# Two attention layers and two mixtures of experts on 8 cores: the loads, constants and low parts of the opening rearranged, with new orders of work

## The chip, the cores and the metric

The kernel runs on one Trainium2 chip, on 8 cores. Every core computes 2 of the 16 sequences, and the cores exchange nothing. The time is device microseconds of the slowest core. Three runs of the kernel before took 286.77, 287.14 and 289.25 us: the median is 287.14 us.

## The reference, cut to what matters

The input is (16, 256, 128) in float32. A core holds 2 sequences of 256 tokens with 128 features. Four blocks follow each other:

```python
# L0_attn: 16 heads of 8, with a learned term for the distance
q, k, v = proj(Wq, bq), proj(Wk, bk), proj(Wv, bv)
dist = clip(arange(L)[None] - arange(L)[:, None], -64, 8) + 64
attn = softmax((q k^T + einsum('bhld,lrd->bhlr', q, dist_emb[dist])) * scale)
out = (attn v) Wo^T + bo
# L0_ffn: mixture of 8 experts, F = 512, top 2, silu
n = layer_norm(x); x = x + n + (n @ mix_w + mix_b); n = layer_norm(x, g2, be2)
probs = softmax(n @ router_w); combine = top 2 of probs
out = x + sum_e combine_e * (silu(n @ w1[e] + b1[e]) @ w2[e] + b2[e])
# L1_attn: 16 heads, no distance term; L1_ffn: an attention, layer norms,
# then 8 experts with the exact gelu, top 2 with a second softmax
```

Each block works on a layer norm of its input, and the results of an attention and of a mixture are added to the tokens. In the program L0_attn and the mixture of L0_ffn read the same tokens and run beside each other, and so do L1_attn, the attention of L1_ffn and the mixture that follows it.

## The kernel before

**The tiles.** Tokens of a sequence are two tiles of 128 (T = 2), and features are the 128 columns. There are 6 attentions on a core (`WEIGHTS_OF`, `SEQUENCE_OF`): 0 and 1 are L0_attn of the two sequences, 2 to 5 the two attentions of layer 1. There are 4 mixtures, numbered 0 to 3: two of layer 0, two of layer 1.

**The order.** Each engine runs a list of steps, written out by hand in `ORDER` (L78 to L169): `scores.5` is the step "scores" number 5. An engine does its steps in the order of its list. Every step waits for the semaphores that it needs, and what stands behind a waiting step waits too. SyncE issues all loads first, one after the other (L454 to L468), and then its own list.

**Opening of a sequence (L0).** VectorE takes the variance of the tokens (`var_x`, L1181), GpSimd the inverse root (`root`, L518), VectorE normalises (`norm_x`, L1191). A second norm of the result is the mixture's input (`var_n1`, `norm_n1`). TensorE transposes the normalised tokens with the identity `eye`, a part of the block `const` (`turn_x`, L840), ScalarE copies them out of PSUM (`take_x`, L639). TensorE then projects q and k (`project`, L854), a pair of head groups at a time: `q.0` and `q.1` belong to attention 0, `q.2` and `q.3` to attention 1. The weights wq and wk stand in HBM in four copies side by side (256 KB each).

**High and low parts.** q and k are kept as a rounded high part and what is left, the low part. ScalarE writes the high parts (`take_high`, L651) and then, for 32 of the 128 partitions, the full values into a tile `full` (`take_full`, L659). GpSimd subtracts (`low_parts`, L556). After `take_full` ScalarE gives the PSUM bank `small` free (L672). `small` is one bank that many steps share: a step of TensorE that writes it first waits until the reader of the step before has counted up `small_read` (`open_bank`, L834).

**Spread and scores.** `spread.n` (L863) multiplies q by a 0/1 matrix, and VectorE masks the result with `rmask` (`mask_spread`, L1220). GpSimd masks q by head (`mask`, L533). `scores.i` (L879) then adds the products with the keys, the two far distances and the near distances (L905, L912, L918) in PSUM; the first needs all four masked spreads. VectorE takes block maxima (`partial_max`, L1230), TensorE turns them (`turn_max`), VectorE takes the last maximum (`minus_max`), GpSimd spreads it (`spread_max`, L548), TensorE subtracts (`subtract`, L950), and ScalarE takes the exponential (`exp`, L719). `values` multiplies by v.

**Mixture.** `gain_n1` on GpSimd and `take_n1` on ScalarE feed `mix`, then `turn_hid`, `logits`, the router's small steps on VectorE, and per expert two `up` steps (L1042), `hidden` and `tanh` on ScalarE, `silu` on VectorE, two `down` steps (L1064) and `add` on VectorE. The weights w1 and w2 of a layer are 2 MB each and one load each (L445). `half_b1` on GpSimd waits for router0_loaded.

**Layer 1.** q and k of attentions 2 to 5 (`qk`, `high`, `low`) go through HBM and back to be laid out by head: SyncE's `put` and `copies` (L471, L476), then `most`, `maxima` and `score`. These are the waits of TensorE behind the middle of the span.

Waits that the change touches stand in TensorE's loop:

```python
if what == "turn_x":
    if i == 0: pe.wait_ge(const_loaded, counts[const_loaded])     # L1086
elif what in ("q", "k"):
    if i == 0: pe.wait_ge(attn0_loaded, counts[attn0_loaded])     # L1094; 6 loads
elif what == "spread":
    if i == 0: pe.wait_ge(spread_ready, 1); pe.wait_ge(rel_loaded, counts[rel_loaded])
```

## Time and profile before

| | |
|---|---|
| median of 3 runs | 287.14 us |
| the profiled execution | 288.87 us |
| its span, slowest core (3) | 287.1 us |
| spans of the 8 cores | 281.9 to 287.1 us |
| mean granted clock of the cores | 0.973 to 0.986 |
| TensorE busy | 256.9 us (90%) |
| VectorE busy | 187.4 us (65%) |
| ScalarE busy | 165.5 us (58%) |
| GpSimd busy | 70.7 us (25%) |
| read from HBM | 14.64 MB |

The profile is of one execution, and of its slowest core. The span is from the first to the last instruction; the execution's own time is 1.8 us longer. The granted clock is the share of full speed that TensorE was given: 1.0 is 2.4 GHz and 0.5 is 1.2 GHz, and a stretch with a value between had both. A TensorE that is "busy" at the low clock does less in the same time. An engine's wait ends with a releaser, which stands in brackets in the timeline.

### The profile page before, as it was taken

To read this page: it belongs to the slowest core of one execution; us is meant where nothing else is said; L and a number is where in the kernel's file an instruction comes from. 1 tells how busy PE (TensorE), PEld (TensorE's weight loads), DVE (VectorE), ACT (ScalarE), POOL (GpSimd) and SP (SyncE) were. 2 spreads that over 40 slices of the span, in tenths; PEclk is the share of its full clock that TensorE was granted. 3 is DMA by queue.
4 is the path that set the end of the run, shared out by engine and by line. 5 is a ranking of instruction groups with operands and counts; after the bars stand their busy time and mean duration, and the time that the engine had idled before them with its cause. 6 is when DMAs were issued, how large, how long until landed. Compare 5 with 4: busy or idle time off the path is not lost.

```text
span 287.1 us, 6193 instructions; the slowest of 8 cores (281.9 to 287.1 us)
## 1 busy us (share of the span) xinstructions
PE 256.9 (90%) x2344; PEld 213.8 (74%) x2344; DVE 187.4 (65%) x458; ACT 165.5 (58%) x324; POOL 70.7 (25%) x74
## 2 busy tenths in 40 slices
PE   0759799999999899998999999979989999999991
PEld 0548677778888799796888686757777776889991
DVE  3266984998788958687899876459859313462214
ACT  2360156675657236768454769894324999995140
POOL 4388657553016330415000002310000002000000
PEclk9986799999999999999999999999979999999998
DMA  6999698000000000015400000411510000000000
GB/s 144 237 297 279 122 278 242 11 0 2 0 2 1 2 0 2 0 75 165 128 4 21 2 0 21 162 24 75 108 23 0 21 2 2 0 2 18 2 0 21
DMA packets 13661, 17.93 MB, mean 62 GB/s; under 512 B 2352, under 2 KB 8512, under 8 KB 13632
## 3 DMA queue, kind: packets, MB, share of 16 engines
q1 hardware_dynamic: 13632, 17.53, 22.4%
q8 instruction: 19, 0.31, 0.4%
q14 instruction: 10, 0.08, 0.1%
HBM read 14.64 MB, written 2.36 MB: 59 GB/s over the span
## 4 chain that ended last, share of the span: by engine, by line
PE 57%; DVE 14%; DMA 10%; ACT 7%; issue 4%; SPq 4%; POOL 1%; DVEq 0%; ACTq 0%; POOLq 0%
PE down_bank L1078 8%; PE value_bank L1078 8%; PE up_bank L1060 8%; PE score L1060 6%; DMA qs<-by_head 5%; PE score L918 4%; SPq L483 3%; DMA by_head<-halves 3%; PE small L851 3%; PE value_bank L980 2%; PE score L1014 2%; DVE pm L1234 2%; PE score L1028 2%; DMA wo<-in_L_attn_Wo 2%; ACT probs L730 2%
## 5 line engine op out<-in xcount | busy, mean ns | idle before, releaser
L730 ACT ACTIVATE probs<-score 128x1024 f32<-128x1024 f32 x48 | 47.4, 1023 | 15.7 <-PE score L954 11.8
L1060 PE MATMUL up_bank<-hidT,w 128*128 128x256 f32 x176 | 47.4, 392 | 0.5 <-ACT half_up L705 0.4
L522 POOL TENSOR_TENSOR rstd<-ve,half 128x2 f32<-128x2 f32 x12 | 8.7, 723 | 146.0 <-DVE ve L1189 145.9
L1274 DVE TENSOR_REDUCE most<-score 128x4 f32<-128x1024 f32 x32 | 38.1, 1221 | 10.0 <-PE score L1014 8.7
L705 ACT ACTIVATE half_up<-up_bank,half_b 128x256 f32<-128x256 f32 x64 | 26.9, 473 | 26.3 <-PE up_bank L1060 25.6
L1078 PE MATMUL value_bank<-w,hT 128*128 128x128 f32 x256 | 34.2, 282 | 1.1 <-DVEq L1377 1.1
L1060 PEld LDWEIGHTS up_bank<-hidT,w 128*128 128x128 f32 x176 | 30.5, 191 | 5.5 <-ACT half_up L705 1.3
L1078 PEld LDWEIGHTS value_bank<-w,hT 128*128 128x128 f32 x256 | 32.1, 196 | 3.0 <-issue 1.5
L1078 PE MATMUL down_bank<-w,hT 128*128 128x128 f32 x256 | 32.9, 278 | 1.2 <-DVE nm L1247 0.7
L1078 PEld LDWEIGHTS down_bank<-w,hT 128*128 128x128 f32 x256 | 30.6, 192 | 3.4 <-issue 2.1
L551 POOL TENSOR_TENSOR shift<-nm,const 16x512 fp32r<-16x512 f32 x16 | 17.8, 1111 | 49.2 <-DVE nm L1247 48.8
L1353 DVE SCALAR_TENSOR_TENSOR hT<-tanh_up,half_up 128x512 f32<-128x512 f32 x32 | 23.4, 733 | 2.7 <-ACT tanh_up L713 1.5
L918 PE MATMUL score<-qx,toep 128*128 128x128 f32 x168 | 24.5, 290 | 0.0
L1234 DVE TRANSPOSE_TENSOR_REDUCE pm<-score 128x16 f32<-128x512 f32 x32 | 21.8, 701 | 3.1 <-PE score L918 2.1
L918 PEld LDWEIGHTS score<-qx,toep 128*128 128x128 f32 x168 | 22.8, 207 | 0.0
L707 ACT ACTIVATE hT<-score,b 128x256 f32<-128x256 f32 x40 | 16.0, 481 | 11.1 <-PE score L1060 10.9
L713 ACT ACTIVATE tanh_up<-half_up 128x512 f32<-128x512 f32 x32 | 20.2, 632 | 0.9
L1060 PE MATMUL score<-hidT,w 128*128 128x256 f32 x80 | 18.8, 382 | 0.0
L707 ACT ACTIVATE hT<-up_bank,b 128x256 f32<-128x256 f32 x24 | 10.0, 470 | 15.1 <-PE up_bank L1060 15.1
L980 PE MATMUL value_bank<-probs,vz 128*32 128x128 f32 x512 | 17.3, 276 | 0.2 <-ACT probs L730 0.2
L1060 PEld LDWEIGHTS score<-hidT,w 128*128 128x128 f32 x80 | 14.5, 190 | 2.0 <-ACT hT L707 0.3
L905 PE MATMUL score<-qm,ks 128*128 128x256 f32 x64 | 15.8, 329 | 0.2 <-ACT probs L730 0.2
(167 smaller groups left out, 410.5 us busy)
## 6 DMA issues: line engine op xcount, KB each, us to landing
w<-in_L_ffn_w SPq DMA_DIRECT2D x1, 2048.0 KB, 13.1
w<-in_L_ffn_We SPq DMA_DIRECT2D x1, 2048.0 KB, 11.5
by_head<-halves SPq DMA_DIRECT2D x4, 512.0 KB, 3.1
ks<-by_head SPq DMA_DIRECT2D x12, 128.0 KB, 3.2
qs<-by_head SPq DMA_DIRECT2D x12, 128.0 KB, 3.5
rows<-in_rows SPq DMA_DIRECT2D x1, 768.0 KB, 7.2
qs<-mostT SPq DMA_DIRECT2D x4, 128.0 KB, 2.7
const<-in_const SPq DMA_DIRECT2D x1, 492.0 KB, 6.5
```

What stands on the lines that cost most here:

```text
L551: pool.tensor_tensor(shift[0:16, k % 2, :, :], nm[:, k % 2, :].unsqueeze(1).broadcast_to((16, 16, 32)), const[0:16, EYE16:EYE16 + 16].unsq ...
L705: last = act.activation(half_up[:, i % 2, ft % 2, :], src, ACT.Identity, scale=0.5, bias=half_b1[:, at])
L707: last = act.activation(hT[:, e % HIDDEN, ft, :], src, ACT.Gelu, bias=b1[:, 1, at])
L713: act.activation(tanh_up[:, i % 2, :, :], half_up[:, i % 2, :, :], ACT.Tanh).then_inc(tanh_done.sem, 1)
L730: act.activation(probs[:, x % KEPT, :], src[:, :], ACT.Exp, scale=SCALE).then_inc(probs_ready.sem, 1)
L918: last = pe.matmul(view[:, :, m * RHO:(m + 1) * RHO], toep[:, at:at + P], qx[:, s // T % 2, :, l0:l0 + RHO], start=False, stop=True, skip_ ...
L980: last = pe.matmul(values_out[GD * n:GD * (n + 1), 0:P], vz[:, att % 2, kb, u, PAIR * (z % G) + e, :], p[:, at:at + P], start=u == kb == 0 ...
L1060: last = pe.matmul(hidden_bank(i)[:, (ft % 2) * L:(ft % 2 + 1) * L], w1[:, layer_of(f), e, ft * P:(ft + 1) * P], hidT[:, f % B, :], start= ...
L1078: last = pe.matmul(down_out[place][:, t * D:(t + 1) * D], hT[:, e % HIDDEN, ft, t * P:(t + 1) * P], w2[:, layer_of(f), e, ft, :], start=ft ...
L1234: last = v.tensor_reduce(pm[:, k % 2, kb * 16:(kb + 1) * 16], score_of(("scores", k))[:, kb * UH * U:(kb + 1) * UH * U].rearrange("p (b c) ...
L1274: v.tensor_reduce(most[:, att % 2, :, PAIR * jp:PAIR * jp + PAIR, g].rearrange("p t e -> p e t"), score_of(("most", m)).rearrange("p (e t ...
L1353: v.scalar_tensor_tensor(hT[:, e % HIDDEN, 2 * pair:2 * pair + 2, :], tanh_up[:, i % 2, :, :], 1.0, half_up[:, i % 2, :, :], ALU.add, ALU. ...
```

## The change

- The identity `eye` (64 KB) and the spreading matrix (128 KB, only the 64 rows that are not zero) are tiles and loads of their own, `rmask` is 16 columns that are read repeatedly instead of 256, and `const` shrinks from 492 KB to 52 KB. Gains and biases of q and k become one small block `cols`.
- ScalarE issues six loads ahead of its list (eye, wk, cols, spread, wv, const), SyncE the rest. Most loads have a semaphore of their own. The rows are split in 5 and 7, w1 and w2 of each layer in halves of 4 experts, and wo of L0 follows later.
- wq and wk of L0 come from HBM once (64 KB each) and are repeated on the chip: `copy_wq` on ScalarE, `copy_wk` on GpSimd.
- The low parts of q and k of L0 are written by VectorE straight from PSUM: bank + bias - high part, two instructions a pair, steps `q_low` and `k_low`. The steps `full_q` and `full_k` of ScalarE and `q_low`, `k_low` of GpSimd are gone. The bank `small` is now given free by VectorE.
- GpSimd sets three more tiles to zero at the start (spread, b2, gT, together 1024 columns), and b2 and gT become 128 partitions high. SyncE waits for those ahead of the load of b2.
- The lists of all engines but SyncE's are new. A function `fill`, which would issue matmuls without use, is there, but no list calls it: TensorE is left idle where it waits.

```diff
-EYE = 0
-RMASK = EYE + P
-HMASK = RMASK + L
+RMASK = 0
+HMASK = RMASK + RHO
 EYE16 = HMASK + GH
 LOWER = EYE16 + 16
-SPREAD = LOWER + E * E
-MARK = SPREAD + GH * P
+MARK = LOWER + E * E
 NCONST = MARK + G
+
+
+BQ, BK, BQK, GAIN = 0, G, 2 * G, 2 * G + 2
+NCOLS = GAIN + len(GAINS)
+FIRST_ROWS = 5
+EARLY = E // 2
 
...
-        turn_x.0 turn_n1.0 q.0 k.0 k.1 q.1 v.0 spread.0 spread.1 spread.2 spread.3 mix.0 scores.0 scores.1 spread.4
-        scores.2 scores.3 turn_max.0 spread.5 spread.6 subtract.0 turn_max.1 spread.7 scores.4 scores.5 turn_x.1
-        subtract.1 q.2 turn_max.2 scores.6 scores.7 q.3 values.0 turn_max.3 subtract.2 k.2 turn_values.0 scores.8
-        subtract.3 v.1 scores.9 spread.8 scores.10 turn_max.4 scores.11 turn_hid.0 values.1 logits.0 turn_max.5
-        subtract.4 up.0 k.3 scores.12 up.1 subtract.5 scores.13 up.2 scores.14 scores.15 turn_max.6 spread.9 up.3 down.0
-        turn_gates.0 down.1 b2.0 up.4 values.2 spread.10 up.5 turn_max.7 down.2 up.6 down.3 down.4 up.7 down.5 spread.11
...
+        turn_x.0 q.0 k.0 turn_n1.0 k.1 q.1 spread.0 spread.1 mix.0 spread.2 spread.3 v.0 scores.0 scores.1
+        turn_x.1 scores.2 v.1 turn_max.0 scores.3 q.2 subtract.0 q.3 scores.4 turn_max.1 scores.5 turn_hid.0 subtract.1
+        logits.0 up.0 turn_max.2 k.2 scores.6 up.1 values.0 up.2 scores.7 spread.4 up.3 down.0 down.1 up.4 spread.5
+        subtract.2 down.2 spread.6 up.5 turn_max.3 down.3 spread.7 up.6 turn_values.0 subtract.3 scores.8 up.7 scores.9
+        scores.10 up.8 turn_max.4 k.3 values.1 up.9 turn_values.1 subtract.4 spread.8 scores.11 down.4 spread.9 down.5
+        down.6 spread.10 scores.12 turn_max.5 scores.13 turn_gates.0 up.10 subtract.5 turn_max.6 b2.0 up.11 scores.14
+        scores.15 up.12 spread.11 subtract.6 turn_max.7 down.7 down.8 down.9 values.2 spread.12 scores.16 spread.13
+        subtract.7 scores.17 turn_values.2 down.10 spread.14 down.11 turn_max.8 scores.18 values.3 spread.15 subtract.8
+        scores.19 turn_values.3 turn_n1.1 up.13 scores.20 up.14 turn_max.9 turn_ao.0 scores.21 mix.1 down.12 down.13
...
-        take_x.0 high_q.0 full_q.0 high_k.0 high_k.1 high_q.1 take_n1.0 full_q.1 full_k.0 full_k.1 exp.0 take_x.1 exp.1
...
+        copy_wq.0 take_x.0 high_q.0 high_k.0 take_n1.0 high_k.1 high_q.1 take_x.1 high_q.2 exp.0 high_q.3 take_hid.0
+        exp.1 router_exp.0 hidden.0 tanh.0 high_k.2 hidden.1 tanh.1 take_values.0 hidden.2 tanh.2 hidden.3 tanh.3
+        hidden.4 exp.2 tanh.4 hidden.5 tanh.5 hidden.6 exp.3 tanh.6 hidden.7 tanh.7 hidden.8 tanh.8 high_k.3
+        take_values.1 hidden.9 exp.4 tanh.9 take_gates.0 hidden.10 exp.5 tanh.10 hidden.11 tanh.11 hidden.12 exp.6
...
-        var_x.0 norm_x.0 var_n1.0 norm_n1.0 bias0.0 var_x.1 take_v.0 mask_spread.0 mask_spread.1 mask_spread.2
-        mask_spread.3 add_mix.0 partial_max.0 partial_max.1 mask_spread.4 partial_max.2 minus_max.0 mask_spread.5
-        partial_max.3 mask_spread.6 minus_max.1 norm_x.1 mask_spread.7 var_x1.0 partial_max.4 partial_max.5 norm_x1.0
...
+        var_x.0 norm_x.0 var_n1.0 norm_n1.0 bias0.0 q_low.0 k_low.0 var_x.1 mask_spread.0 mask_spread.1 add_mix.0
+        k_low.1 mask_spread.2 mask_spread.3 take_v.0 norm_x.1 q_low.1 partial_max.0 partial_max.1 var_n1.1 minus_max.0
+        take_v.1 partial_max.2 norm_n1.1 bias0.1 q_low.2 var_x1.0 partial_max.3 norm_x1.0 minus_max.1 q_low.3
+        partial_max.4 partial_max.5 take_logits.0 minus_max.2 router.0 compare.0 silu.0 choose.0 k_low.2 silu.1 silu.2
+        mask_spread.4 partial_max.6 partial_max.7 silu.3 mask_spread.5 add.0 mask_spread.6 silu.4 minus_max.3 add.1
...
-        root.0 root.1 spread_copy.0 far.0 q_low.0 mask.0 gain_n1.0 k_low.0 q_low.1 mask.1 place.0 k_low.1 shift.0
-        half_b1.0 root.2 mask.2 shift.1 root.3 shift.2 q_low.2 mask.3 shift.3 q_low.3 k_low.2 root.4 shift.4 mask.4
...
+        root.0 copy_wk.0 spread_copy.0 root.1 far.0 gain_n1.0 mask.0 mask.1 half_b1.0 root.2 place.0 root.3 shift.0
+        mask.2 root.4 shift.1 shift.2 mask.3 shift.3 shift.4 mask.4 shift.5 shift.6 clear.2 mask.5 shift.7 shift.8
...
             load(sp, x0_loaded, X[:, 0:T, :], x[:, 0:T, :])
-            load(sp, const_loaded, const[:, :], a["const"])
-            load_attention(sp, attn0_loaded, 0)
+            load(sp, wq_loaded, wq_once[:, :, :].rearrange("p g c -> p (g c)"), a["L0_attn_Wq"])
+            load(sp, mix_loaded, mixw[:, :], a["L0_ffn_mix_w"])
+            load(sp, rows_loaded, rows[:, 0:FIRST_ROWS, :], a["rows"][0:FIRST_ROWS].partition_broadcast(P))
             load(sp, rel_loaded, far[:, :], a["far"])
             load(sp, rel_loaded, toep[:, :], a["toep"])
-            load(sp, gains_loaded, gains[:, :], a["gains"])
-            load(sp, rows_loaded, rows[:, :, :], a["rows"].partition_broadcast(P))
             load(sp, x1_loaded, X[:, T:, :], x[:, T:, :])
-            load(sp, router0_loaded, mixw[:, :], a["L0_ffn_mix_w"])
-            load_router(sp, router0_loaded, 0)
-            load_experts(sp, 0)
-            load_attention(sp, loaded1, 2)
-            load_attention(sp, loaded1, 1)
-            load_router(sp, loaded1, 1)
-            load_experts(sp, 1)
+            load(sp, router0_loaded, rw[:, 0, :], a["L0_ffn_router_w"])
+            load(sp, router0_loaded, b1[:, 0, :], a["L0_ffn_b1"])
+            load_experts(sp, 0, 0, 0)
+            sp.wait_ge(pads_ready, 2)
+            load(sp, router0_loaded, b2[0:E, 0, :], a["L0_ffn_b2"])
+            load_experts(sp, 0, 1, 0)
+            load_experts(sp, 0, 0, 1)
+            load(sp, wo_loaded, wo[:, 0, :], a["L0_attn_Wo"])
+            load_experts(sp, 0, 1, 1)
+            for n in (2, 1):
+                name = ATTN[n]
+                load(sp, loaded1, wqk[:, n - 1, 0, :], a[f"{name}_Wq"])
+                load(sp, loaded1, wqk[:, n - 1, 1, :], a[f"{name}_Wk"])
+                load(sp, loaded1, wv[:, n, :], a[f"{name}_Wv"])
+                load(sp, loaded1, wo[:, n, :], a[f"{name}_Wo"])
+            load(sp, more_rows_loaded, rows[:, FIRST_ROWS:, :], a["rows"][FIRST_ROWS:].partition_broadcast(P))
+            load(sp, loaded1, rw[:, 1, :], a["L1_ffn_Wr"])
+            load(sp, loaded1, b1[:, 1, :], a["L1_ffn_be1"])
+            load(sp, loaded1, b2[0:E, 1, :], a["L1_ffn_be2"])
+            for half in range(2):
+                for which in range(2):
+                    load_experts(sp, 1, which, half)
...
+            load(act, eye_loaded, eye[:, :], a["eye"])
+            load(act, wk_loaded, wk_once[:, :, :].rearrange("p g c -> p (g c)"), a["L0_attn_Wk"])
+            load(act, cols_loaded, cols[:, :], a["cols"])
+            load(act, spread_loaded, spread_once[:, :], a["spread"])
+            load(act, wv_loaded, wv[:, 0, :], a["L0_attn_Wv"])
+            load(act, const_loaded, const[:, :], a["const"])
...
+                elif what == "copy_wq":
+                    act.wait_ge(wq_loaded, counts[wq_loaded])
+                    act.activation(wq[:, :, :].rearrange("p g (h c) -> p g h c", h=GH),
+                                   wq_once[:, :, :].unsqueeze(2).broadcast_to((P, G, GH, GD)), ACT.Copy).then_inc(wq_ready, 1)
...
+            pool.memset(spread[:, :, :].bitcast(f32), 0.0).then_inc(zero_ready, 1)
+            pool.memset(b2[:, :, :], 0.0).then_inc(pads_ready, 1)
+            pool.memset(gT[:, :], 0.0).then_inc(pads_ready, 1)
+            pool.wait_ge(zero_ready, 1)
+            pool.wait_ge(vp_ready, 2)
+            pool.wait_ge(pads_ready, 2)
...
+            def copy_wk():
+
+                pool.wait_ge(wk_loaded, counts[wk_loaded])
+                pool.tensor_copy(wk[:, :, :].rearrange("p g (h c) -> p g h c", h=GH),
+                                 wk_once[:, :, :].unsqueeze(2).broadcast_to((P, G, GH, GD))).then_inc(wk_ready, 1)
+                pool.wait_ge(wk_ready, 1)
...
+                if e % EARLY == 0 and pair == 0:
+                    loaded = up_loaded[layer_of(f)][e // EARLY]
+                    pe.wait_ge(loaded, counts[loaded])
                 if e == 0 and pair == 0:
...
-            pe.wait_ge(shift_ready, 1)
-            pe.wait_ge(vp_ready, 2)
+            begun = set()
             for what, i in work("tensor"):
-                if what == "turn_x":
-                    if i == 0:
-                        pe.wait_ge(const_loaded, counts[const_loaded])
+                begun.add((what, i))
+                if what == "fill":
+                    if ("scores", 3) not in begun:
+                        fill(i, score[1][:, 512:512 + P])
+                    else:
+                        pe.wait_ge(k_split.sem, k_split.at(0, 2))
+                        fill(i, up_bank[:, 0:P])
+                elif what == "turn_x":
+                    if i == 0:
+                        pe.wait_ge(eye_loaded, counts[eye_loaded])
                     elif i == B:
 
                         pe.wait_ge(loaded1, counts[loaded1])
...
                 elif what in ("q", "k"):
                     att, pair = divmod(i, 2)
                     if i == 0:
-                        pe.wait_ge(attn0_loaded, counts[attn0_loaded])
+                        pe.wait_ge(wq_ready if what == "q" else wk_ready, 1)
...
-                v.tensor_tensor(qx[:, i % 2, 2 * n:2 * n + 2, :],
-                                spread_bank(i, n)[:, :].rearrange("p (h l) -> p h l", h=2),
-                                rmask.unsqueeze(1).broadcast_to((P, 2, L)), ALU.mult).then_inc(qx_out.sem, 1)
+                v.tensor_tensor(qx[:, i % 2, 2 * n:2 * n + 2, :].rearrange("p h (m r) -> p (h m) r", r=RHO),
+                                spread_bank(i, n)[:, :].rearrange("p (c r) -> p c r", r=RHO),
+                                rmask, ALU.mult).then_inc(qx_out.sem, 1)
                 v.wait_ge(qx_out.sem, qx_out.at(i, n + 1))
                 if spread_bank(i, n) is small:
+                    close()
+
+            def low_parts(what, i):
+
+                att, pair = divmod(i, 2)
+                parts, bias, lo, taken, split = {"q": (qs, bq, GD, q_taken, q_split), "k": (ks, bk, 2 * GD, k_taken, k_split)}[what]
+                bank, rows_ = projected(att, what, pair), slice(lo, lo + GD)
+                v.wait_ge(taken.sem, taken.at(att, pair + 1))
+                for g in (2 * pair, 2 * pair + 1):
+                    own = parts[rows_, att % 2, g, :]
+                    last = v.scalar_tensor_tensor(own, bank[rows_, (g % 2) * L:(g % 2 + 1) * L], bias[rows_, g:g + 1],
+                                                  own.bitcast(f32), ALU.add, ALU.subtract)
+                last.then_inc(split.sem, 1)
+                v.wait_ge(split.sem, split.at(att, pair + 1))
+                if bank is small:
                     close()
...
```

## Rows read from the trace of the kernel before

**Rows 1.** By stretch: length, busy PE PEld DVE ACT POOL, granted clock, DMA share, GB/s.

```profile
14.91:20.00 5.09, 2.77 (x12) 2.05 (x11) 2.86 (x8) 3.79 (x9) 3.92 (x5) 0.91 0.94 302
20.00:26.20 6.20, 5.39 (x23) 4.59 (x23) 3.61 (x6) 0.82 (x2) 5.98 (x4) 0.52 1.00 303
26.20:32.80 6.60, 4.94 (x33) 3.68 (x31) 5.77 (x12) 1.02 (x1) 4.33 (x8) 1.00 0.62 158
32.80:35.60 2.80, 2.78 (x13) 2.79 (x14) 2.77 (x3) 0.00 (x0) 2.30 (x2) 0.50 0.79 139
```

**Rows 2.** The same for two stretches of 40 us behind the opening.

```profile
60.00:100.00 40.00, 38.20 (x312) 33.26 (x310) 34.42 (x70) 22.71 (x46) 14.46 (x12) 1.00 0.01 1
180.00:220.00 40.00, 35.54 (x325) 28.01 (x324) 27.87 (x63) 21.22 (x46) 3.09 (x4) 0.96 0.25 65
```

**Rows 3.** Waits of TensorE from 0 to 60 us: total, times, longest.

```profile
PE small L843 <- DMA const<-in_const: 8.0, 1, 8.0
```

**Rows 4.** Timeline 0 to 12 us: start, us, engine, line, operation, [idle before <- releaser].

```profile
0.74 0.45 SPq L420 DMA_DIRECT2D X<-in_L_attn_hidden_states  x1
...
1.81 0.95 POOL L512 MEMSET vp<- 128x1024 f32 x1
...
3.36 0.49 DVE L1184 BATCH_NORM_STATS2 stats<-X 128x6 f32<-128x128 f32 x2 [3.36 <-DMA X<-in_L_attn_hidden_states]
...
4.53 0.69 POOL L522 TENSOR_TENSOR rstd<-ve,half 128x2 f32<-128x2 f32 x1 [1.51 <-DVE ve L1189]
...
5.25 0.60 DVE L1196 TENSOR_SCALAR xn<-X,mv,rstd 128x128 f32<-128x128 f32 x2 [0.88 <-POOL rstd L522]
...
7.92 0.67 POOL L611 CAST spread<-const 128x512 fp32r<-128x512 f32 x1 [0.18 <-DMA const<-in_const]
...
8.04 0.66 PE L843 MATMUL small<-const,xn 128*128 128x128 f32 x2 [8.04 <-DMA const<-in_const]
...
8.74 0.38 ACT L643 ACTIVATE xT<-small 128x256 f32<-128x256 f32 x1 [6.50 <-PE small L843]
...
10.05 1.35 PEld L859 LDWEIGHTS score<-xT,wq 128*128 128x128 f32 x4 [0.48 <-DMA wo<-in_L_attn_Wo]
10.05 2.07 PE L859 MATMUL score<-xT,wq 128*128 128x256 f32 x4
```

**Rows 5.** Timeline 13 to 39 us, same columns.

```profile
13.75 0.43 DVE L1179 TENSOR_TENSOR res<-X,rows 128x256 f32<-128x256 f32 x1 [5.08 <-DMA rows<-in_rows]
...
19.55 0.77 PE L875 MATMUL small<-qs,spread 128*128 128x256 f32 x2 [0.80 <-DVEq L1173]
...
23.93 0.77 PE L905 MATMUL score<-qm,ks 128*128 128x256 f32 x2
...
31.74 1.02 ACT L730 ACTIVATE probs<-score 128x1024 f32<-128x1024 f32 x1 [9.77 <-PE score L954]
...
32.18 1.89 POOL L541 TENSOR_TENSOR qm<-qs,const 128x1024 fp32r<-128x1024 f32 x1
...
32.57 2.70 DVE L1196 TENSOR_SCALAR xn<-X,mv,rstd 128x128 f32<-128x128 f32 x2 [0.17 <-issue]
...
36.88 0.72 PE L954 MATMUL score<-shift,ones 128*128 128x512 f32 x2
...
37.74 1.10 PE L859 MATMUL small<-xT,wq 128*128 128x256 f32 x4
```

**Rows 6.** One line each: ns min/median/max of one, first and last start.

```profile
L1294 DVE SCALAR_TENSOR_TENSOR halves<-small,bqk,halves x4: 473/474/476, 130.9 to 197.0; 128x256 fp32r<-128x256 f32 x4
...
L1223 DVE TENSOR_TENSOR qx<-small,const x14: 669/683/691, 20.4 to 85.4; 128x512 f32<-128x512 f32 x14
...
L668 ACT ACTIVATE full<-small,bq x4: 450/459/469, 39.7 to 43.1; 32x256 f32<-32x256 f32 x4
...
L563 POOL TENSOR_TENSOR qs<-full,qs x4: 1257/1260/1268, 14.1 to 45.4; 32x512 fp32r<-32x512 f32 x4
...
L656 ACT ACTIVATE qs<-small,bq x4: 468/472/477, 38.9 to 42.3; 128x256 fp32r<-128x256 f32 x4
```

488 lines of the change are left out of this document (233 added, 255 removed).

## The prediction, made before the changed kernel was run

> **What bounds the kernel now.** I read the busy time by stretch first. From 60 to 100 us TensorE is busy 38.20 of 40 us; from 180 to 220 us, where the later attentions wait for copies through HBM, 35.54 of 40 [rows 2]. So behind the opening the time is TensorE's own work in TensorE's own order, and an edit of the opening can win only what TensorE loses there. It loses in three ways. First, it does nothing until 8.04 us, and that one wait, 8.0 us, is for the block of constants [rows 3]. Second, it has holes: it is busy 2.77 of the 5.09 us from 14.91, and 4.94 of the 6.60 us from 26.20. Third, behind each of these two sparse stretches its granted clock stands at 0.52 and 0.50, the 1.2 GHz level, for 6.2 and 2.8 us [rows 1]. The price of the low level: the same projection (four instructions on 128x256) takes 2.07 us at 10.05 and 1.10 us at 37.74, at the high one [rows 4, 5].
>
> The timeline says what ended those waits: the landing of the constants at 8.0, of wo at 10.05 (q.0 waits for a semaphore on which six loads count), of all twelve rows at 13.75 [rows 4, 5]. From 26.2 on another engine is full: VectorE is busy 5.77 of 6.60 and 2.77 of 2.80 us [rows 1]. The change puts work on exactly that engine.
>
> **The change, step by step.** Times are those of the profiled span.
>
> *Start.* X lands at 3.36 and the normalised tokens are written at 5.85; only the identity is missing [rows 4]. In the change it is 64 KB, the first load of ScalarE's queue, and const, 492 KB before, is 52 KB. turn_x.0 goes from 8.04 to 5.9. GpSimd gets three more memsets, together 1024 columns: 0.95 us by the row of that width, against the 1.51 us for which it idles ahead of the first root [rows 4]. Six loads issued by ScalarE at 0.45 us each (SyncE's issue) are 2.7 us, then the table load and copy_wq. copy_wq is 512 columns where the copy of 256 took 0.38 us, so under 0.8 [rows 4]. I place its end at 5.7, 1.3 us before it is needed. If it were 2 us later, q.0 would be 0.7 late. copy_wk and the copy of spread on GpSimd are 0.67 each [rows 4] and lie between roots 0 and 1. They end at about 6.6, and root 1 comes at about 7 (5.85 and the 1.17 us that lie between X and root 0). The loads up to the rows were 2.28 MB, landed at 13.75 after an issue at 0.74: 175 KB per us. At that rate the 955 KB that now precede bias0 are there by 6.5 to 7.5, and it asks for them at 8.7; half_b1 asks at 17 for a b2 behind some 2.4 MB, there at about 14.5. Both are hidden, with over 1 us and over 2 us to spare.
>
> The rate says that the link is full and not the queue. The Trainium skill says it too (DMA: Bandwidth & Descriptors, "Issuing engines are not separate DMA queues"): loads issued by several engines run on the same 16 engines and interleave, so a second queue saves only issue time. By that rule the identity delays X by its own 64 KB, and the start would be 0.3 to 0.4 us less early than in my sum.
>
> *Projections.* With the transposes at 0.66 and the copy at 0.38 us [rows 4], q.0 starts at 7.0 instead of 10.05. Four projections, three at the low level and one at the high, with turn_n1 between them, take about 7.2 us (they overlap a little). spread.0 starts at 14.2 instead of 19.55 [rows 5], 5.3 us earlier.
>
> *Low parts.* The change removes 16 activations of 0.459 us (7.3 us of ScalarE) and 8 GpSimd subtractions of 1.26 us (10.1 us) and adds 16 operations to VectorE. No row has this operation on 32 partitions. The nearest is the same operation, adding a bias to PSUM and subtracting, at 128x256: 0.473 us [rows 6]. Bounds: 0.34 us (half the row of 512 columns, 0.683) and 0.69. I take 0.473, so 0.95 per pair and 7.6 us in all (5.4 to 11). With two high parts at 0.472 each ahead of it [rows 6], q_low.0 ends at 11.0 and k_low.0 at 12.8, both before spread.0, so the first pair is free. The rest stand in VectorE's queue ahead of work on which TensorE waits.
>
> *To the first scores.* From spread.0 VectorE has mask_spread.0 and .1 (0.683 each), the two adds of the mixture behind mix.0 (0.43 each), k_low.1 (0.95), mask_spread.2 and .3. With the first spread at its low level price of 0.77 and mix.0 at twice that [rows 5, 6], the last mask ends at about 20.1. scores.0 starts at 20.2 instead of 23.93 [rows 5]: 3.7 earlier, 1.6 of the lead being spent on the low part and on the mixture's place. Reading 16 repeated columns instead of 256 costs the mask nothing in my sum; the element count is the same.
>
> *To the first exponential.* TensorE has turn_x.1, v.1 and q.2 here in place of spread.4 to .6 and turn_max.1: nearly equal work. VectorE has take_v.0, norm_x.1, q_low.1 and var_n1.1 more and three masks less. I come to 28.8 for exp.0, against 31.74 [rows 5]: 2.9 earlier.
>
> *To subtract.1.* This is where I expect the giving back. q.3 needs the small bank, which is now closed by VectorE's q_low.2, behind take_v.1, partial_max.2, norm_n1.1 and bias0.1; before, ScalarE closed it. mask.2 on GpSimd starts at about 27.5, as norm_n1.1 does. In the profile two normalisations beside such a mask (1.89 us) last 2.70 us, against 0.60 alone [rows 4, 5]. That puts q_low.2's end at 31.4 and leaves TensorE idle for 2.6 us. subtract.1 comes at 36.3 against 36.88, but with 1.0 us more of TensorE's work behind it (v.1, q.2, q.3, turn_hid.0, less four spreads): a lead of 1.6. Without the collision it is 3.1, and with scores.0 at the high level 1 us more. I take 2.5.
>
> *Behind it.* up.0 starts at 38 instead of behind 52 and needs only the first half of w1, there by 12 to 14 us, so TensorE has work that needs neither masks nor maxima. Each of its pieces has ScalarE's and VectorE's share behind it, so this changes order and not sum: 0. At 180 to 220 us, 4.5 us are idle [rows 2]. The new order has qk.5 some ten steps earlier, so that the last copies land earlier relative to most.24. The bounds are 0 and 4.5; I take 1. The last steps (down.63, turn_ao.5, o.5) are as before: 0.
>
> Sum: 2.5 + 1 = 3.5 us. The profiled run is 288.87 (span 287.1), 1.7 above the median of 287.14, so it would give 285.4, and the median gives **283.6**.
>
> **The rivals.**
> *Nothing gained.* VectorE is the bound between 20 and 50 us, and the low parts cost up to 0.69 us each. Then the last 2.5 us of the lead go too, and the median is 285.5 to 287.5. For: VectorE is full from 26.2 to 35.6 [rows 1]. Against: GpSimd is rid of 10.1 us with which VectorE collides, and the router's work moves earlier. That the loads do not come earlier at all ends here too. Chance 0.27.
>
> *More gained.* The new order also closes the idle time at 180 to 220 us, 4.5 us, besides an opening without the collision (4): 279 to 280.5. For: the waits are there in the rows. Against: the copies' own chain is untouched. Chance 0.11.
>
> *Slower, by the clock.* The spreads, mixture and scores from 14.2 to 37 us are about 15.5 us of work at the high level. Nothing fills TensorE's holes there. In the profile, stretches busy for 54% and 75% are followed by the low level [rows 1], and 14.2 to 20.2 would be of that kind, the 2.6 us hole another. If all of it ran at 1.2 GHz, by the ratio 2.07 to 1.10 it would take 13.5 us more, of which my sum has 3 already and about 5 fall into holes: 5.5 us more than summed; with the ups behind it at the low level for some us, up to 8. Median 289.5 to 291.5. It decides once the extra low time passes 3.5 us. Against it: at the low level a queue of ready work forms, TensorE is busy throughout, and that is what preceded each rise (the projections from 10.05). The Trainium skill (TensorE: Matmul & The Clock Gate, "What's actually happening") states the same two levels and that idleness brings the low one; by it, leaving TensorE idle where it waits is the dangerous part of this change. Chance 0.12.
>
> **How the numbers follow.** About 1% (2.9 us) is what a measurement can tell from no change. The forecast, a gain of 2 to 5 us (282 to 285), has 0.50, and 0.43 of it lies beyond 2.9 us. Faster: 0.43 + 0.11 = 0.54. Same: 0.07 + 0.27 = 0.34. Slower: 0.12. The range from 280.2 to 288.0 leaves out half of the third case and the slower one.
>
> **What would show it.** turn_x.0 near 6 and q.0 near 7; spread.0 near 14, scores.0 near 20, exp.0 near 29; a low part near 0.47 us; TensorE waiting for VectorE at q.3; low clock only behind holes; the idle time at 180 to 220 us down by about 1 us. The forecast is wrong if VectorE's share of 20 to 50 us is no longer near full, if the low level lasts past 37 us, or if TensorE's idle time behind 60 us moves by more than 2 us either way.

## The result and the profile after

The change takes 285.21 us in the median of 20 runs (282.29 to 316.08); the kernel before took 287.72 us on the same chip (286.45 to 314.85, 20 runs). The ratio is 0.9892, with a 95% interval of 0.9868 to 0.9916: 3.1 us less. The highest runs belong to a second, disturbed state of the chip and stand in no comparison. Forecast were 283.6 us against 287.14, a gain of 3.5 us, and a range of 280.2 to 288.0.

The slowest core's time moves by a few tenths from run to run, so I compare by a second number too: the mean of the eight cores' spans, here called the **mean core**. For the kernel before it was 284.6 and 284.8 us in two later groups of runs, for the change 280.7 (standard error 0.1). The profiled runs agree: 284.4 and 280.4. The gain by this number is 4.0 us. By an estimate it may be some 0.5 us too large: the spans of the cores weren't kept for the kernel before in the group in which the change ran, and there its slowest core took 287.96 us in the mean, against 288.30 and 288.85 in the two later groups. So a difference under 0.5 us between the change and a later run is not a finding.

The profile after is of core 0, the slowest (282.3 us; the run took 284.13). The cores' view shows spans from 278.3 to 282.3 and clocks from 0.961 to 0.985.

```profile
core 0: 282.3 us, clock 0.961
...
core 6: 278.3 us, clock 0.979
```

By stretch, the columns of [rows 1]; the first four stretches end where the named waits of TensorE begin or end, the last two answer to [rows 2]:

```profile
core 0: us, PE busy (x) PEld busy (x) DVE busy (x) ACT busy (x) POOL busy (x), PEclk, DMA share, GB/s
11.30:17.50 6.20, 3.16 (x19) 2.58 (x17) 5.44 (x12) 2.86 (x7) 5.43 (x5) 1.00 1.01 299
17.50:27.00 9.50, 8.18 (x45) 7.74 (x45) 7.74 (x22) 0.38 (x1) 3.97 (x7) 0.64 1.02 295
27.00:31.83 4.83, 1.57 (x6) 1.03 (x7) 4.49 (x8) 1.75 (x3) 2.77 (x2) 0.96 0.85 257
31.83:35.60 3.77, 3.77 (x17) 3.39 (x18) 2.58 (x10) 0.84 (x2) 0.69 (x1) 0.60 1.05 266
60.00:100.00 40.00, 39.22 (x362) 35.34 (x360) 31.39 (x63) 18.73 (x35) 15.68 (x13) 1.00 0.01 2
180.00:220.00 40.00, 36.96 (x269) 29.44 (x270) 27.78 (x58) 21.46 (x45) 2.05 (x3) 0.87 0.16 49
```

The opening has the same shape as before: a sparse stretch and then a low clock, twice. TensorE is busy 3.16 of 6.20 us, and the granted clock behind it is 0.64; then busy 1.57 of 4.83 us, and 0.60 behind it. From 60 to 100 us TensorE is busy 39.22 us instead of 38.20, and from 180 to 220 us 36.96 instead of 35.54, at a clock of 0.87 instead of 0.96 [rows 2]. The first of these holds on every core. The second is a matter of which core one looks at: in the mean over the eight cores TensorE is busy 36.84 us of this stretch before and 36.87 after.

The timeline of the opening, core 0 (columns as in [rows 4]):

```profile
3.63 0.49 DVE L1205 BATCH_NORM_STATS2 stats<-X 128x6 f32<-128x128 f32 x2 [3.63 <-DMA X<-in_L_attn_hidden_states]
...
5.54 0.97 DVE L1217 TENSOR_SCALAR xn<-X,mv,rstd 128x128 f32<-128x128 f32 x2 [0.90 <-POOL rstd L714]
5.57 0.61 POOL L728 COPY wk<-wk_once 128x512 f32<-128x512 f32 x1
...
6.66 0.66 PE L839 MATMUL small<-eye,xn 128*128 128x128 f32 x2 [6.66 <-DVE xn L1217]
...
7.82 0.61 POOL L801 CAST spread<-spread_once 64x512 fp32r<-64x512 f32 x1 [1.65 <-DMA spread_once<-in_spread]
...
7.88 2.05 PE L855 MATMUL score<-xT,wq 128*128 128x256 f32 x4 [0.56 <-ACT xT L521]
8.51 0.69 POOL L714 TENSOR_TENSOR rstd<-ve,half 128x2 f32<-128x2 f32 x1
9.24 1.20 DVE L1217 TENSOR_SCALAR n<-xn,mv,rstd 128x128 f32<-128x128 f32 x2 [1.68 <-POOL rstd L714]
...
11.26 0.87 DVE L1259 SCALAR_TENSOR_TENSOR qs<-score,cols,qs 32x256 fp32r<-32x256 f32 x2
...
12.95 0.59 PE L871 MATMUL small<-qs,spread 128*128 128x256 f32 x2
...
16.20 0.68 PE L847 MATMUL small<-mixw,n1T 128*128 128x128 f32 x4 [2.43 <-DVEq L1194]
17.65 0.66 PE L871 MATMUL small<-qs,spread 128*128 128x256 f32 x2 [0.76 <-DVEq L1194]
...
20.70 0.77 PE L902 MATMUL score<-qm,ks 128*128 128x256 f32 x2
...
27.77 2.16 DVE L1217 TENSOR_SCALAR n<-xn,mv,rstd 128x128 f32<-128x128 f32 x2
27.95 1.89 POOL L740 TENSOR_TENSOR qm<-qs,const 128x1024 fp32r<-128x1024 f32 x1
...
30.76 0.87 DVE L1259 SCALAR_TENSOR_TENSOR qs<-small,cols,qs 32x256 fp32r<-32x256 f32 x2
...
37.28 0.70 PE L956 MATMUL score<-shift,ones 128*128 128x512 f32 x2
```

Reading down: the transpose starts when `xn` is written and no longer when the constants land; q.0 follows at 7.88 instead of 10.05 [rows 4]; spread.0 at 12.95 instead of 19.55, scores.0 at 20.70 instead of 23.93 [rows 5]. GpSimd, whose queue now has `copy_wk` and `spread_copy` between the roots 0 and 1, waits 1.65 us for the load of `spread_once`, and root.1 stands behind it (8.51), so n comes at 9.24. At q.3 TensorE waits as the prediction said, and longer:

```profile
PE small L847 <- DVEq L1194: 3.5, 2, 2.4
PE small L855 <- DVEq L1194: 3.3, 2, 3.1
```

These are two lines of TensorE's waits from 0 to 60 us (total, times, longest), both for the bank `small`. The second is q.3, the first mix.0 and v.0.

Then comes what I didn't expect. subtract.1 starts at 37.28, later than the 36.88 of before [rows 5]. Over the eight cores the picture is plainer (mean start, us; the runs of the last three columns are told below; the last one ran on another chip, whose kernel before had a mean core of 285.6):

| | before | change | loads_old_lists | lists_old_open | loads_n1_late |
|---|---|---|---|---|---|
| turn_x.0 | 7.09 | 6.73 | 6.69 | 7.34 | 6.77 |
| q.0 | 9.94 | 7.96 | 9.84 | 10.56 | 7.99 |
| spread.0 | 19.56 | 14.31 | 18.80 | 16.96 | 15.98 |
| scores.0 | 23.70 | 21.78 | 22.89 | 23.22 | 19.84 |
| subtract.0 | 30.99 | 29.19 | 30.38 | 34.46 | 27.11 |
| subtract.1 | 36.57 | 38.56 | 36.02 | 41.92 | 33.01 |
| mean core | 284.6 to 284.8 | 280.7 | 281.8 | 284.7 | 280.5 |

At subtract.1 the change is 2.0 us behind, and it ends 4.0 us ahead. Of the 2.0 us, 1.0 is more work of TensorE ahead of that point (busy 22.9 instead of 21.8 us) and 1.0 is more idle time (15.7 instead of 14.7 us).

Core 0 is a favourable core for the opening. exp.0 starts there at 29.05, but at 30.14 in the mean of the eight, against 31.76 before.

### The profile page after: what moved, and what is told of

Read it like the earlier page. It is cut to its first block, busy times and chain, and to the rows that moved or that the text cites. A ratio compares the mean times of both kernels' runs of the same rounds, so it can differ in the third digit from the quotient of the medians.

```text
span 282.3 us, 6203 instructions; the slowest of 8 cores (278.3 to 282.3 us)
## 1 busy us (share of the span) xinstructions
PE 253.6 (90%) x2344; PEld 214.0 (76%) x2344; DVE 192.9 (68%) x474; ACT 158.1 (56%) x309; POOL 61.2 (22%) x70
## 4 chain that ended last, share of the span: by engine, by line
PE 70%; DVE 15%; ACT 6%; issue 5%; POOL 1%; DMA 1%; DVEq 1%; ACTq 0%; POOLq 0%
PE up_bank L1064 14%; PE value_bank L1083 9%; PE down_bank L1083 9%; PE score L1064 6%; PE score L915 5%; PE small L847 4%; PE score L1016 3%; PE value_bank L982 3%; PE score L902 2%; PE score L956 2%; PE value_bank L975 2%; DVE hT L1389 2%; PE score L1030 2%; PE small L839 2%; DVE pm L1270 2%
## 5 line engine op out<-in xcount | busy, mean ns | idle before, releaser
L592 ACT ACTIVATE probs<-score 128x1024 f32<-128x1024 f32 x48 | 47.6, 1024 | 12.1 <-PE score L956 8.7
L1064 PE MATMUL up_bank<-hidT,w 128*128 128x256 f32 x176 | 50.1, 409 | 2.4 <-ACT hT L569 2.0
L567 ACT ACTIVATE half_up<-up_bank,half_b 128x256 f32<-128x256 f32 x64 | 26.8, 472 | 22.0 <-PE up_bank L1064 21.8
L1064 PEld LDWEIGHTS up_bank<-hidT,w 128*128 128x128 f32 x176 | 31.7, 199 | 8.7 <-ACT hT L569 2.8
L1083 PE MATMUL value_bank<-w,hT 128*128 128x128 f32 x256 | 33.1, 276 | 1.2 <-DVE hT L1389 1.2
L1083 PEld LDWEIGHTS value_bank<-w,hT 128*128 128x128 f32 x256 | 31.2, 192 | 2.4 <-DVE hT L1389 1.6
L1083 PEld LDWEIGHTS down_bank<-w,hT 128*128 128x128 f32 x256 | 31.7, 195 | 1.5 <-issue 0.4
L1389 DVE SCALAR_TENSOR_TENSOR hT<-tanh_up,half_up 128x512 f32<-128x512 f32 x32 | 26.1, 822 | 4.2 <-ACT tanh_up L575 3.0
L750 POOL TENSOR_TENSOR shift<-nm,const 16x512 fp32r<-16x512 f32 x16 | 17.0, 1061 | 48.3 <-DVE nm L1283 48.1
L1270 DVE TRANSPOSE_TENSOR_REDUCE pm<-score 128x16 f32<-128x512 f32 x32 | 22.6, 710 | 3.3 <-PE score L915 2.0
L915 PEld LDWEIGHTS score<-qx,toep 128*128 128x128 f32 x168 | 22.1, 202 | 0.0
L575 ACT ACTIVATE tanh_up<-half_up 128x512 f32<-128x512 f32 x32 | 20.2, 631 | 1.0
L569 ACT ACTIVATE hT<-score,b 128x256 f32<-128x256 f32 x40 | 15.7, 479 | 7.0 <-PE score L1064 6.8
L1064 PE MATMUL score<-hidT,w 128*128 128x256 f32 x80 | 18.9, 382 | 0.0
L740 POOL TENSOR_TENSOR qm<-qs,const 128x1024 fp32r<-128x1024 f32 x8 | 15.6, 1947 | 11.3 <-PE score L915 11.0
## 6 DMA issues: line engine op xcount, KB each, us to landing
w<-in_L_ffn_w SPq DMA_DIRECT2D x2, 1024.0 KB, 10.7
```

The source lines that it names most:

```text
L567: last = act.activation(half_up[:, i % 2, ft % 2, :], src, ACT.Identity, scale=0.5, bias=half_b1[:, at])
L569: last = act.activation(hT[:, e % HIDDEN, ft, :], src, ACT.Gelu, bias=b1[:, 1, at])
L575: act.activation(tanh_up[:, i % 2, :, :], half_up[:, i % 2, :, :], ACT.Tanh).then_inc(tanh_done.sem, 1)
L592: act.activation(probs[:, x % KEPT, :], src[:, :], ACT.Exp, scale=SCALE).then_inc(probs_ready.sem, 1)
L915: last = pe.matmul(view[:, :, m * RHO:(m + 1) * RHO], toep[:, at:at + P], qx[:, s // T % 2, :, l0:l0 + RHO], start=False, stop=True, skip_ ...
L1064: last = pe.matmul(hidden_bank(i)[:, (ft % 2) * L:(ft % 2 + 1) * L], w1[:, layer_of(f), e, ft * P:(ft + 1) * P], hidT[:, f % B, :], start= ...
```

## The experiments

Eleven kernels were run, in three groups, each with the kernel before beside them. Its mean core was 284.55 us beside open_old_lists, lists_old_open, low_parts_back and old_tail_lists, 284.84 beside loads_old_lists, root1_first, early_and_swap and fill, and 285.61 beside eye_late, loads_n1_late and best1, which ran on another chip. A mean core "above" or "below before" is against that of its own group. The change itself was not in these groups, so "below the change" compares with its 280.7 of the first runs.

### Lists against loads

**open_old_lists** is the change with the old lists: the new loads, constants and low parts on VectorE, but every engine in its old order, with the new steps put in (`copy_wq`, `copy_wk`, the low parts on VectorE).

```diff
- turn_x.0 q.0 k.0 turn_n1.0 k.1 q.1 spread.0 spread.1 mix.0 spread.2 spread.3 v.0 scores.0
+ turn_x.0 turn_n1.0 q.0 k.0 k.1 q.1 v.0 spread.0 spread.1 spread.2 spread.3 mix.0 scores.0
...
  vector
+ bias0.0 q_low.0 k_low.0 var_x.1 take_v.0 mask_spread.0 mask_spread.1 k_low.1 mask_spread.2
```

> The changed kernel's loads, constants, copies and low parts on VectorE, but the lists of work of the kernel before (with only the new steps put in and the removed ones taken out). Theory A (the gain is made by the new order behind the opening; the opening's lead is spent by subtract.1): the time is that of the kernel before within 1 us, ratio 0.997 to 1.004, although q.0 starts 2 us earlier. Theory B (the gain is the earlier start, carried to the end): ratio 0.989 to 0.992, as the whole change.

Measured: 295.47 us, ratio 1.0229 [1.0185, 1.0272], mean core 291.07, 6.5 us above before. Neither theory had this; q.0 starts at 11.96 in the mean, 2.0 us later than before instead of 2 us earlier. TensorE's waits from 0 to 60 us, core 6:

```profile
PE small L846 <- DVE n L1224: 4.8, 1, 4.8
PE small L878 <- DVEq L1201: 3.1, 5, 0.9
PE down_bank L956 <- DVE pm L1284: 2.1, 2, 1.7
PE small L878 <- DVE qs L1266: 1.9, 1, 1.9
```

In the old order turn_n1.0 is second, and it needs n, which root.1 behind the waiting copy of spread makes late: 4.8 us. And q_low.1, which now closes `small`, stands behind masks and maxima. So two things cost time here, and this run doesn't separate them: the place of root.1 and the place of the low parts. loads_old_lists below differs in both and ends some 9 us lower, with q.0 2.1 us earlier. The place of root.1 accounts for those 2.1 us of the start; that the low parts make up most of the rest is likely and not shown. Whether another place in the old lists would do wasn't tried.

**lists_old_open** is the reverse: the loads, constants and low parts of before under the new lists, with the removed steps put back in their places.

```diff
- copy_wq.0 take_x.0 high_q.0 high_k.0 take_n1.0 high_k.1 high_q.1
+ take_x.0 high_q.0 full_q.0 high_k.0 full_k.0 take_n1.0 high_k.1 full_k.1 high_q.1 full_q.1
```

> The kernel before with its one queue, its 492 KB of constants and its low parts on ScalarE and GpSimd, but with the new lists of work (the removed steps put back behind their high parts). Theory A: most of the gain stays, ratio 0.988 to 0.993, in spite of a start at 8 us. Theory B: no gain, ratio 0.998 to 1.005, since the order alone moves no wait for a load. In both, q.3 starts without the 3.1 us hole, since ScalarE gives the bank free.

Measured: 289.14 us, ratio 1.0016 [0.9992, 1.0039], mean core 284.66: nothing, as theory B had it, though not for its reason. The table above shows what this nothing is made of. subtract.1 starts at 41.9 instead of 36.6 us, 5.3 us later. Up to there TensorE is busy 1.2 us more (23.0 against 21.8 in the mean of the cores; it does v.1, q.2, q.3 and turn_hid.0 less the spreads) and idle 4.2 us more (18.9 against 14.7). So the new lists, with the old loads and low parts, cost some 4 us in the opening. The two largest waits that they add are at turn_x.1, 2.6 to 3.1 us for `xn`, and at q.3, 1.45 us for ScalarE, on every core. Behind subtract.1 the lists give about as much back: TensorE is idle 2.1 us less there and busy 2.8 us less, of which 1.2 is the work done earlier.

**low_parts_back** is the change with the low parts again on ScalarE and GpSimd, new loads and new lists kept.

> The changed kernel with the low parts of q and k back on ScalarE (16 copies of 0.46 us) and GpSimd (8 subtractions of 1.26 us), loads and lists otherwise as in the change. Theory 1 (low parts on VectorE cost time, since VectorE closes the bank on which q.3 waits): 1 to 2 us faster than the change, ratio 0.983 to 0.987. Theory 2 (VectorE collides less with GpSimd when the subtractions are gone, and that pays for them): equal to the change or up to 1.5 us slower, ratio 0.989 to 0.995.

Measured: 287.24 us, ratio 0.9954 [0.9927, 0.9981], mean core 282.70. From lists_old_open to here are the loads: 2.0 us by the mean core, and subtract.1 2.4 us earlier (41.92 to 39.50). From here to the change are the low parts: 2.0 us, and subtract.1 0.9 us earlier (39.50 to 38.56). The trace shows where those come from. On core 3 GpSimd has two low parts and a mask ahead of the root of the second sequence, and turn_x.1 waits for it by way of `xn`:

```profile
23.62 0.72 POOL L743 TENSOR_TENSOR rstd<-ve,half 128x2 f32<-128x2 f32 x1
...
26.40 0.69 PE L883 MATMUL small<-eye,xn 128*128 128x128 f32 x2 [2.58 <-DVE xn L1261]
```

The wait is 1.2 to 3.1 us on the eight cores. In the change the same root starts at 19.18 on core 3, and turn_x.1 waits on no core. Against that q.3 waits 3.1 us there instead of 1.45 here. So VectorE's low parts win at turn_x.1, by freeing GpSimd, more than they lose at q.3.

**loads_old_lists** has only the new loads, constants and copies, under the old lists and with the low parts as before. root.1 stands ahead of `spread_copy.0` on GpSimd.

> The kernel before, its lists and its low parts on ScalarE and GpSimd, with the new loads and constants alone (and the copies of wq and wk, root.1 ahead of the copy of spread). Tells which part of the new opening costs 6.5 us under the old lists. Theory L (the low parts on VectorE, for which the old lists have no place): ratio 0.992 to 1.000. Theory W (the loads themselves, landing later or holding up GpSimd): ratio 1.010 to 1.020.

Measured: 284.84 us, ratio 0.9857 [0.9815, 0.9899], mean core 281.80, 3.0 us below before, more than theory L allowed. So the loads alone, with root.1 in its better place, bring three quarters of the change's gain by the mean core, and all of it by the ratio (the intervals overlap). TensorE's order is that of before, instruction by instruction, so the two profiled runs can be laid on each other without a correction for work: the median lead over the eight cores is 0.6 to 0.8 us from 32 to 60 us, 1.3 at 80, 1.5 from 120 to 180, and 2.2 to 2.7 from 208 to 264 us. The lead grows behind the opening; which wait closed at each of these places I didn't trace.

### Does a lead at the start reach the end?

My first reading of the profile after was that the lead of the first transpose is eaten at subtract.1 and that the gain comes from behind. **eye_late** moves the identity's load from the front of ScalarE's queue to SyncE, behind `toep`.

```diff
-            load(act, eye_loaded, eye[:, :], a["eye"])
...
             load(sp, rel_loaded, toep[:, :], a["toep"])
+            load(sp, eye_loaded, eye[:, :], a["eye"])
```

> The change with one load moved: the identity is asked for by SyncE behind the Toeplitz rows instead of first of all by ScalarE. turn_x.0, which needs only X and the identity, then starts between 8 and 10 us instead of at 6.7. Theory A (the lead of the first transpose is eaten before subtract.1, where the projections, the low parts and VectorE's queue set the pace, and what lands in the end comes from the lists between 57 and 106 us): the mean core ends within 0.5 us of the change's 280.7, ratio 0.987 to 0.991. Theory B (what TensorE loses at the start it loses at the end, one for one): the mean core is 1.3 to 3 us above the change, ratio 0.994 to 1.0.

Measured: 289.68 us, ratio 0.9978 [0.9946, 1.0011], mean core 284.50, 1.1 us below before, where the change is 4.0 below: a loss of 2.9. On core 3:

```profile
11.16 0.66 PE L839 MATMUL small<-eye,xn 128*128 128x128 f32 x2 [11.16 <-DMA eye<-in_eye]
```

Over the cores turn_x.0 starts at 10.50 instead of 6.73, 3.8 us later. Laid on the change's run instruction by instruction, TensorE is 3.5 us behind in the median core from 40 to 180 us and 2.7 in the mean, and 3.3 and 3.0 at 220; the profiled spans differ by 3.5. Theory B holds: about three quarters of what is lost at the start is lost at the end. My first reading falls. What hid the lead at subtract.1 was the new order's own cost there, as lists_old_open shows.

**root1_first** puts root.1 ahead of the copy of spread on GpSimd, so that n doesn't wait for a load.

```diff
- root.0 copy_wk.0 spread_copy.0 root.1 far.0
+ root.0 copy_wk.0 root.1 spread_copy.0 far.0
```

> The changed kernel with one step moved: on GpSimd root.1 stands ahead of spread_copy.0 instead of behind it. In the changed kernel's profile the load of the spreading matrix is there at 7.8 to 10.7 us, by core, and root.1, which needs only VectorE's variance of 7.6 us, starts behind it. Theory (the late n1 delays bias0, q_low.0 and so the spreads): scores.0 1 to 2.5 us earlier, time 1 to 2 us below the change, ratio 0.982 to 0.986. Rival (the lead is eaten at q.3 and behind anyway): ratio 0.988 to 0.991.

Measured: 284.29 us, ratio 0.9826 [0.9773, 0.9879], mean core 279.75, 0.9 us below the change. On core 1, where the load lands late, GpSimd's rows of the change and of this run:

```profile
10.73 0.61 POOL L801 CAST spread<-spread_once 64x512 fp32r<-64x512 f32 x1 [4.46 <-DMA spread_once<-in_spread]
...
11.42 0.69 POOL L714 TENSOR_TENSOR rstd<-ve,half 128x2 f32<-128x2 f32 x1
...
12.15 0.68 DVE L1217 TENSOR_SCALAR n<-xn,mv,rstd 128x128 f32<-128x128 f32 x2 [4.50 <-POOL rstd L714]
```

```profile
7.46 0.69 POOL L720 TENSOR_TENSOR rstd<-ve,half 128x2 f32<-128x2 f32 x1 [1.53 <-DVE ve L1216]
8.46 0.60 POOL L807 CAST spread<-spread_once 64x512 fp32r<-64x512 f32 x1 [0.30 <-DMA spread_once<-in_spread]
```

The root comes 4 us earlier. Over the cores scores.0 starts at 20.88 instead of 21.78, 0.9 us earlier (the theory said 1 to 2.5). The intervals of this run and the change overlap a little, so by the slowest core alone the step isn't settled.

**early_and_swap** puts q_low.2 ahead of norm_n1.1 and bias0.1 on VectorE, and scores.4 ahead of q.3 on TensorE: both aim at the wait of 3.1 us at q.3.

```diff
- minus_max.0 take_v.1 partial_max.2 norm_n1.1 bias0.1 q_low.2 var_x1.0
+ minus_max.0 take_v.1 partial_max.2 q_low.2 norm_n1.1 bias0.1 var_x1.0
...
- subtract.0 q.3 scores.4 turn_max.1
+ subtract.0 scores.4 q.3 turn_max.1
```

> The changed kernel with two steps moved: on VectorE q_low.2 ahead of norm_n1.1 and bias0.1, on TensorE scores.4 ahead of q.3. This takes away the 3.1 us in which TensorE waits at q.3 on every core. Theory (a hole of the opening is lost time, since TensorE bounds what is behind): 2 to 3 us below the change, ratio 0.979 to 0.983. Rival (VectorE's sum of work bounds the stretch from 20 to 55 us, so a hole moved there comes back as another): within 0.5 us of the change, ratio 0.987 to 0.991.

Measured: 284.74 us, ratio 0.9848 [0.9804, 0.9892], mean core 280.04 (standard error 0.5). The wait of 3.1 us at q.3 is gone. But up to subtract.1, which comes 1.9 us earlier, TensorE's idle time is only 0.3 us less than the change's (15.4 against 15.7): the hole comes back in other places, as the rival said. The other 1.6 us is less busy time; q.3 takes 1.03 us here instead of 2.05. Its profiled run is about 2 us ahead of the change's from 40 us to the end, but over the runs the mean core is 0.6 lower, which is about its error. A gain is likely and not shown.

**loads_n1_late** is loads_old_lists with one more step moved: turn_n1.0 behind k.1 (and its copy ahead of high_q.1).

```diff
- turn_x.0 turn_n1.0 q.0 k.0 k.1 q.1 v.0
+ turn_x.0 q.0 k.0 k.1 turn_n1.0 q.1 v.0
...
- high_k.0 high_k.1 high_q.1 take_n1.0 full_q.1
+ high_k.0 high_k.1 take_n1.0 high_q.1 full_q.1
```

> The new loads and constants under the old lists, with the two masks' engines and the low parts as before (a run of it gave a mean core of 281.8 us, 3.0 below before), and one step moved: turn_n1.0 goes from second place on TensorE to behind k.1, and take_n1.0 ahead of high_q.1 on ScalarE. In that run TensorE waited 1.8 us for n at turn_n1.0 while the copy of X's transpose was ready, so q.0 should start at about 8 us instead of 9.6, and v.0 lose part of its wait of 1.5 us. Theory A (the old lists pass a lead at the start on to the end, since TensorE is the bound behind it): the mean core ends 1 to 1.5 us lower, 280.3 to 280.8, ratio 0.981 to 0.985. Theory B (VectorE, whose masks wait only for spreads but which is full from 26 us on, sets the pace of the opening): subtract.1 as in that run, the mean core within 0.4 us of 281.8.

Measured: 284.35 us against 289.85, ratio 0.9816 [0.9775, 0.9857], mean core 280.54, 5.1 us below before. TensorE on core 3:

```profile
7.96 2.05 PE L900 MATMUL score<-xT,wq 128*128 128x256 f32 x4 [0.57 <-ACT xT L531]
...
13.21 0.58 PE L884 MATMUL small<-eye,n 128*128 128x128 f32 x2
...
16.46 0.47 PE L916 MATMUL small<-qs,spread 128*128 128x256 f32 x2 [0.83 <-DVEq L1239]
...
20.28 0.62 PE L947 MATMUL score<-qm,ks 128*128 128x256 f32 x2
...
32.83 0.70 PE L1001 MATMUL score<-shift,ones 128*128 128x512 f32 x2
```

subtract.1 is at 32.83, against 36.88 before [rows 5], with nearly the order of before. Against loads_old_lists q.0 is 1.9 us earlier in the mean, subtract.1 3.0, and the mean core 2.0, each against its own before (the two ran on different chips). In this run the low parts are still with ScalarE and GpSimd. So the new loads need neither the low parts on VectorE nor most of the new order to give as much as the change does.

### The clock

**fill** is the change with matmuls of 128 columns, whose result nothing reads, in TensorE's holes: 16 behind spread.1, 6 behind mix.0, 8 behind spread.3 and 40 ahead of q.3.

> The changed kernel with idle matmuls of 128x128 in TensorE's four holes: 16 ahead of mix.0, 6 ahead of spread.2, 8 ahead of v.0 and 40 ahead of q.3. They add nothing to the result. Theory (the low clock behind the holes costs time: 20 to 26 and 32 to 35.6 us are at 1.2 GHz): granted clock of 20 to 40 us from 0.8 to near 1.0, about 1.5 to 2.5 us below the change, ratio 0.981 to 0.985. Rival (work at the low clock only shrinks the next wait for VectorE): clock up, time within 0.5 us of the change.

Measured: 284.82 us, ratio 0.9869 [0.9815, 0.9923], mean core 280.24, 0.4 below the change with a standard error of 0.3: no gain is shown, and none of the 1.5 to 2.5 us of the theory. The same stretches as for the change (this run's slowest core, 5; columns stretch, length, busy PE, clock, DMA share, GB/s):

```profile
11.30:17.50 6.20, 6.20 (x39) 1.00 0.93 253
17.50:27.00 9.50, 7.76 (x59) 1.00 0.93 269
27.00:31.83 4.83, 4.62 (x38) 1.00 0.88 168
31.83:35.60 3.77, 3.77 (x32) 1.00 0.99 337
```

The granted clock is 1.00 in all four, where the change had 0.64 and 0.60 in two. q.3 takes 1.08 us instead of 2.05. Up to subtract.1 TensorE's own work, without the filling, takes 19.9 us in the mean of the cores instead of 22.9, and the rest of the time grows from 15.7 to 17.5. So of 3.0 us saved by the clock 1.8 come back as waits, and subtract.1 is 1.2 us earlier. That lead stands to 180 us (from 0.9 behind to 3.4 ahead by core) and is 0.9 from 200 us on. Most of what the low clock costs is covered by the pace of the other engines.

### The tail

**old_tail_lists** has the new lists up to score.8 (165 us) and the old ones behind it.

> The changed kernel with the new lists up to score.8 (about 165 us) and the lists of before behind it. Theory A (the order between 57 and 130 us makes the gain): as the change, ratio 0.988 to 0.992. Rival, from my forecast (the earlier qk.5 closes the idle time at 180 to 220 us and gives 1 us): slower than the change by 1 us, ratio 0.992 to 0.994.

Measured: 283.05 us, ratio 0.9818 [0.9790, 0.9846], mean core 279.93, 0.7 us below the change: it is faster, where one theory had it equal and the other slower. By the slowest core the difference is 2 us (0.9818 against 0.9892, and the intervals don't meet). From 180 to 220 us, core 0 (length, busy PE, clock, DMA share, GB/s):

```profile
180.00:220.00 40.00, 37.21 (x330) 1.00 0.20 57
```

The change has 36.96 us at a clock of 0.87 there on core 0. That is core 0 alone: its clock is 1.00 on four cores of the change and 0.96 on three, and on old_tail_lists 0.96 on five and 1.00 on three, so the clock doesn't explain the difference. The first line below is TensorE's largest wait of the stretch before (core 3), the others are the change's (core 0), where the waits are no longer for the copies through HBM, but for ScalarE in the first ups of the mixture:

```profile
PE score L1014 <- DMA qs<-by_head: 3.1, 2, 1.8
...
PE up_bank L1064 <- ACT hT L569: 2.0, 2, 1.5
PE small L839 <- DVEq L1194: 0.6, 1, 0.6
```

From 160 to 230 us the waits for the copies are 1.6 us in the mean of the cores before, 0.3 in the change, and 0.3 in old_tail_lists too. So they go without the new tail. What the new tail does have more of is idle time from 180 to 200 us: 3.0 us in the mean, against 1.9 with the old tail and 2.5 before.

**best1** puts four edits together: the old tail, root.1 first, q_low.2 early and scores.4 ahead of q.3.

> The change with four edits together that were run one or two at a time: the old lists behind score.8 (165 us), root.1 ahead of the copy of spread on GpSimd, q_low.2 ahead of norm_n1.1 and bias0.1 on VectorE, and scores.4 ahead of q.3 on TensorE. Theory A (they act in different places and add up: 0.7 us, 0.6 to 0.9 us and 0 to 0.6 us by the mean core): mean core 279.0 to 279.4, ratio 0.976 to 0.980. Theory B (the two edits of the opening only move a wait, and the tail's gain is all there is): as the run with the old tail alone, mean core 279.9, ratio 0.980 to 0.983.

Measured: 283.14 us against 289.85, ratio 0.9764 [0.9735, 0.9793], mean core 278.99, 6.6 us below before. The edits add up within their errors, and this is the fastest kernel of the study. The wait at q.3 is gone, and two shorter ones stand around it (TensorE, core 1):

```profile
30.95 0.51 PE L909 MATMUL score<-qm,ks 128*128 128x256 f32 x2 [1.39 <-ACT probs L599]
...
32.19 1.03 PE L862 MATMUL small<-xT,wq 128*128 128x256 f32 x4
34.59 0.27 PE L956 MATMUL down_bank<-eye,pm 128*16 128x128 f32 x1 [1.38 <-DVE pm L1284]
```

q.3 takes 1.03 us here without any filling, and no hole of 3 us precedes it.

## Why the prediction came out as it did

The size came out: 3.5 us forecast, 3.1 by the slowest core and 4.0 by the mean core measured. The path to it did not. The order of events was right up to the first exponential, but in the mean of the cores the lead there was half of what was forecast; behind it both terms of the sum, 2.5 us at subtract.1 and 1 us at 180 to 220 us, failed. That their sum fits is luck.

**Start.** Forecast 5.9, measured 6.66 on core 0 and 6.73 in the mean. Two terms were missing. X landed at 3.71 in the mean of the cores, 0.48 later than the 3.23 of before (0.3 to 0.7 by core). The Trainium skill (DMA: Bandwidth & Descriptors, "Issuing engines are not separate DMA queues") has loads that different engines issue run on the same DMA engines and interleave; the prediction's estimate from it was 0.3 to 0.4 us for the identity alone. The trace agrees in kind and shows somewhat more, but other loads too are issued before X lands. And norm_x.0 took 0.97 us beside GpSimd's copy_wk, where two normalisations alone take 0.60 [rows 4]. I had costed copy_wk by its place in GpSimd's queue and not by what runs on VectorE at the same time. I had also set the start against core 3, the slowest, at 8.04; the mean of before is 7.09, so the first transpose gained 0.36 us over the cores, and q.0 2.0. loads_old_lists, with wo and the constants out of the way and turn_n1.0 still second, leaves q.0 at 9.84: the move of turn_n1.0 is what frees it.

**Loads hidden.** Mostly true, but not for the copy of spread. I had GpSimd finish it at about 6.6 and root.1 at 7. The load landed at 7.8 on core 0, 7.9 on core 6 and 8.4 to 10.7 on the six others, and root.1 waited behind it. I had counted the queue on which a load is asked for and its place in the sum of bytes; I had not bounded the one load that stands ahead of a critical step in GpSimd's queue. root1_first prices it: 0.9 us by the mean core.

**Projections and low parts.** spread.0 was forecast for 14.2 and came at 14.31 in the mean (12.8 to 15.9 by core, by when n arrived). A low part took 0.467 to 0.481 us, against 0.473 taken; the two of a pair overlap a little and take 0.87 together, not 0.95. q_low.0 ended ahead of spread.0 on every core, so it was free, as said.

**To scores.0 and exp.0.** Forecast 20.2 and 28.8; measured 20.70 and 29.05 on core 0. That looks right, and by the eight cores it isn't: 21.78 and 30.14 in the mean, against 23.70 and 31.76 before. So the lead was 1.9 us at scores.0, not 3.7, and 1.6 at exp.0, not 2.9. The late copy of spread is half of what is missing: with root.1 first (root1_first) scores.0 and exp.0 start 0.9 us earlier.

**q.3.** The place, the cause and the engine were right, the size was not: 3.1 us instead of 2.6 on every core (3.05 to 3.11). The collision is to be seen in the rows: norm_n1.1 lasts from 27.77 to 29.93, and the mask from 27.95 to 29.84. Part of the miss is arithmetic: a start at 27.5, 2.70 for the pair, two additions of 0.43 for bias0 and 0.95 for q_low.2 add up to 32.0 and not to 31.4, and 32.0 would have given 3.2 us.

**subtract.1 and behind it.** Here the prediction failed, twice, and the errors cancelled. It said 36.3, with 1.0 us more work behind TensorE: a lead of 1.6 to 3.1, taken as 2.5. The mean start was 38.56 against 36.57, and with the 1.0 us of work taken off that is a loss of 1.0 us. And it said of the work behind, "this changes order and not sum: 0". lists_old_open shows that the new order with the old opening costs some 4 us before subtract.1 and gives about as much back behind it. In the change TensorE's idle time behind subtract.1 falls by 1.9 us (15.3 to 13.3 in the mean of the cores). Its busy time there falls by 4.1 us, of which 1.0 is the work done earlier and the rest closer packing: the single matmuls last 712.8 us together before and 715.1 after, over the whole span, while the time with at least one running fell from 254.4 to 251.4, so they overlap more. A busy share doesn't tell the two apart, and I missed it. The order is not its only source: loads_old_lists, in the order of before, has 252.8 us, and lists_old_open 252.8 too.

What the sum got right all the same is the rule under it. What TensorE wins at the start reaches the end for the most part: eye_late started 3.8 us later and lost 2.9 by the mean core.

**180 to 220 us.** I took 1 us of the 4.5 idle, from the earlier qk.5. The 4.5 us are those of core 3; the mean of the cores was 3.2 before and is 3.1 after, so nothing was won here. The waits for the copies did go, with the old tail as well, and others came, for ScalarE in the ups. old_tail_lists says that the new tail costs 0.7 us by the mean core and 2 by the slowest, so this term had the wrong sign.

**The signs it named.** Two of the three signs of being wrong came. TensorE's idle time behind 60 us moved by 2.1 us (13.95 to 11.82 in the mean), 2.0 of it between 60 and 180 us, where nothing was forecast. And the low level lasted past 37 us on four cores, to 39.5 on core 1. VectorE stayed busy for 24 to 26 of the 30 us from 20 to 50, as said.

**The rivals.** *Nothing gained*, by VectorE: the low parts alone win 2.0 us under the new lists (low_parts_back), so not here; under the old lists (open_old_lists) TensorE does wait for VectorE's queue, beside the late root.1. *Slower, by the clock*: the low level came behind both holes, as that rival said, but filling the holes and lifting the clock to 1.00 won 0.4 us by the mean core, within its error, and not 5. The part of my argument that held was that much of what runs low falls into time in which other engines set the pace: 1.8 of 3.0 us up to subtract.1. *More gained* needed what best1 did by other means: a mean core 6.6 us below before.

What stays open: where in the trace the loads' lead grows between 60 and 80 and again at 200 to 208 us, in kernels whose lists are those of before, and how much of the order's gain behind the opening could be had without its cost in it. Why matmuls pack closer in some of these kernels is open too. loads_n1_late reaches the change's gain from the other side, but a kernel with its opening and the new order behind it wasn't built.

## What to carry to other kernels

Where one engine is the bound behind the opening, most of what it loses at its start is still lost at the end (here 2.9 of 3.8 us); a hole that is closed farther on may come back as another (here 0.3 us of idle time won where a wait of 3.1 was taken away). Look at which load, and which step ahead of it in a helper's queue, its first instructions really wait for, and look at all cores: one core of each run gave a lead of 2.7 us at exp.0, the mean of the cores 1.6. Before a large new order is credited or blamed, run it with the old loads, and the new loads with the old order; here a new order that was worth 0 alone hid a loss of 4 us in one place and a gain of 4 in another. And a lead is compared at the same instruction of the same order, never by the time of one landmark when the work ahead of it has changed.

## What the runs showed of the hardware

- A load of 128 KB on ScalarE's queue, issued at 2.22 us on core 0, landed on the eight cores between 7.8 and 10.7 us in one execution. The cores differ by more than most terms of my sum.
- VectorE's normalisation beside GpSimd's mask: two instructions that take 0.30 us each, the first started at 27.77 ahead of the mask at 27.95, and the pair ended at 29.93. On all eight cores the second ends 0.08 us behind the mask's end, although it began between 0.07 us ahead of and 0.12 us behind the mask's start: that is an instruction that waits for the mask and not one that runs at a lower rate. The Trainium skill (SBUF — State Buffer, "SBUF: two separate sides") has the two engines share a pair of ports that the one that starts first holds for its whole instruction; the trace agrees. The price is what is left of the mask when the second normalisation starts: the pair took 2.16 us instead of 0.60 here. The 2.70 us that the prediction took held more than one mask: in that run the second normalisation ran beside the GpSimd instruction behind the mask too and ended 0.09 us behind that one.
- 70 matmuls in the holes took the granted clock from 0.64 and 0.60 to 1.00 and halved q.3 (2.05 to 1.08 us), at almost no gain in time: here the low clock cost only what no other engine's pace covered.
